# Layer 1 attention front end: query/key chunks projected one step earlier, and another order of SyncE's transfers

## The diff under test

- `slot`: chunk i/2 + 2 is normed and transposed in even slots and projected, split and stored in the following odd slot (before: normed in odd slots, projected in the next even one). For chunk 2 that is slot 1 where it was slot 2, for chunk 3 slot 3 where it was slot 4. Within a slot, SyncE's own entries move: the load of V to its head, the load of the context to its tail, and `stack0` ahead of the stores of the split.
- Prologue: chunk 1 is normed, projected and split ahead of slot 0 (before: projected in slot 0), its stack loads are issued there too, and so are the later weights (`wload0`), all ahead of the load of the first V tile. Expert weights 0 and 1 are loaded after slots 0 and 1 (before: after slots 2 and 3). The folding of the tree's weights (16 matmuls) moves behind the projections of chunk 1, and the bias row behind chunk 1's norm.
- Chunk 1 has its own buffers for the split parts, in space where expert weights come later.

```diff
 def slot(i):
-    chunk = i // CH + (2 if i % CH else 1)
+    chunk = i // CH + 2
     odd, even = ((i % CH == p) * (chunk < NCH) for p in (1, 0))
     tiles, sides = range(CH * chunk, CH * (chunk + 1)), (2 * chunk, 2 * chunk + 1)
+    of("vload0", i)
     of("max0", i, True)
     of("norm1", i - 3)
     of("neg0", i)
     of("exp0", i - 1, True)
-    order += [("norm0", 0, j) for j in tiles] * odd
+    order += [("norm0", 0, j) for j in tiles] * even
     of("ctx0", i - 2)
     of("leafT0", i - 1)
     of("llow0", i - 1)
-    order += [("qk0", 0, u) for u in sides] * even
+    order += [("qk0", 0, u) for u in sides] * odd
     of("clow0", i - 2)
     if i + 1 >= TB - CH:
         of("stack0", i + 1)
     of("vg0", i + 1)
     of("turn1", i - 3)
-    order += [("turn0", 0, j) for j in tiles] * odd
+    order += [("turn0", 0, j) for j in tiles] * even
     of("pv0", i - 1)
-    of("cload0", i - 1)
-    order += [("split0", 0, u) for u in sides] * even + [("low0", 0, j) for j in tiles] * odd
+    if CH <= i < TB - 2 * CH:
+        of("stack0", i + CH)
+    order += [("split0", 0, u) for u in sides] * odd + [("low0", 0, j) for j in tiles] * even
...
     of("tree0", i + 1)
-    of("vload0", i + 1)
-    if CH <= i + CH < TB - CH:
-        of("stack0", i + CH)
+    of("cload0", i - 1)
...
 def orders():
-    alone = enter(first) + [("weights0", 0, 0)] + low(first) + [("weights0", 0, 1)]
-    alone += [("qk0", 0, 0), ("qk0", 0, 1), ("split0", 0, 0), ("split0", 0, 1), ("weights0", 0, 2)] + [("stack0", 0, j) for j in first]
-    alone += [("vg0", 0, 0), ("tree0", 0, 0), ("vload0", 0, 0), ("stats0", 0, 1)] + enter(range(CH, 2 * CH)) + low(range(CH, 2 * CH))
+    second = range(CH, 2 * CH)
+    alone = enter(first) + [("weights0", 0, 0)] + low(first) + [("qk0", 0, 0), ("qk0", 0, 1), ("split0", 0, 0), ("split0", 0, 1)]
+    alone += [("stats0", 0, 0)] + enter(second) + low(second) + [("weights0", 0, 1), ("qk0", 0, 2), ("qk0", 0, 3)]
+    alone += [("stack0", 0, j) for j in first] + [("split0", 0, 2), ("split0", 0, 3), ("fold", 0, 0)]
+    alone += [("vg0", 0, 0), ("tree0", 0, 0), ("stats0", 0, 1)] + [("stack0", 0, j) for j in second] + [("wload0", 0, 0)]
     for i in range(OWN + 2):
-        alone += slot(i) + ([("wload0", 0, 0)], [], [("wload", 0, 0)], [("wload", 0, 1)], [], [])[i]
+        alone += slot(i) + ([("wload", 0, 0)], [("wload", 0, 1)], [], [], [], [])[i]
...
-        parts0 = [take([CH, Q4, 3, KD, UT], BF16) for _ in range(2)]
+        parts0 = [[take([CH, Q4, 3, KD, UT], BF16) for _ in range(2)]]
...
+        free[0] = experts_at
+        parts0.append([take([CH, Q4, 3, KD, UT], BF16) for _ in range(2)])
...
 # SyncE, stack0
                     if ch == 1:
-                        sp.wait_ge(s["low_done"], 2)
+                        sp.wait_ge(s["folds_read"], 1)
...
                     elif n == 1:
-                        sp.wait_ge(s["low_done"], 2)
+                        sp.wait_ge(s["folds_read"], 1)
                         for to in range(CH, 2 * CH):
                             copy_rows(to, s["rows_copied2"])
...
 # ScalarE, qk0
-                    if ch >= 1:
+                    if ch >= 2:
                         act.wait_ge(s[("partsq_stored", "partsk_stored")[side]], 16 * ch)
+                    elif ch == 1:
+                        act.wait_ge(s["split_ready"], n - 1)
...
 # ScalarE, WH (expert weights overwrite chunk 1's parts)
+                    if n == 0:
+                        act.wait_ge(s["partsq_stored"], 2 * 16)
+                        act.wait_ge(s["partsk_stored"], 2 * 16)
```

More of the change, by code:

```diff
@@ L266 @@
 ORDER = ALONE + BESIDE + LAST + END
-LAST_READ = {"turn0": "xlow_ready", "qk0": "qk_whole", "vg0": "tanh_done", "max0": "m0_maxed", "negT0": "nr0_ready",
+FOLDS = 4
+LAST_READ = {"fold": "folds_read", "turn0": "xlow_ready", "qk0": "qk_whole", "vg0": "tanh_done", "max0": "m0_maxed", "negT0": "nr0_ready",
              "exp0": "e0_ready", "pv0": "c0_evac", "leafT0": "llow_ready", "out0": "x2_done",
@@ L285, in share_banks @@
             if event[0] in LAST_READ:
[L286 to L289, removed]
+                taken = [ring[(turn + k) % len(ring)] for k in range(FOLDS if event[0] == "fold" else 1)]
+                turn += len(taken)
+                bank[event] = taken[0]
+                before[event] = [last[n] for n in taken if n in last]
+                last.update((n, event) for n in taken)
+                assert taken == list(range(taken[0], taken[0] + len(taken)))
             elif event in KEPT:
@@ L449, in build @@
             "own_loaded rows_copied1 rows_copied2 const_done zeros_ready pick_ready fold_done high_done low_done "
-            "rest_done brow_loaded bsum_ready blow_ready bias_ready consts_ready ones_ready raw0 raw1 ehigh_done elow_done "
+            "folds_read rest_done brow_loaded bsum_ready blow_ready bias_ready consts_ready ones_ready raw0 raw1 ehigh_done elow_done "
             "d_step p_step "
@@ L554, in _ @@
                     sp.dma_start(scr_qk0[ch, side].rearrange("j c a d h b t -> (d h) (j c a) (b t)"),
-                                 parts0[side].rearrange("p j c a b t -> p (j c a) (b t)")).then_inc(s[("partsq_stored", "partsk_stored")[side]], 16)
+                                 parts0[ch == 1][side].rearrange("p j c a b t -> p (j c a) (b t)")).then_inc(s[("partsq_stored", "partsk_stored")[side]], 16)
                     if n == 1:
@@ L654, in _ @@
             power(0, CH, 1)
-            pool.wait_ge(s["blow_ready"], 1)
-            G.dma_start(bias_r[1:2, :], blow.bitcast(F32)).then_inc(s["bias_ready"], 16)
             for i in range(2):
                 G.memset(V0[i], 1.0).then_inc(s["ones_ready"], 1)
-            power(CH, CH, 2)
             step.did(G.memset(mask_q[:, :], 0.0))
@@ L695, in _ @@
             for kind, g, n in ORDER:
-                if kind == "stats0":
+                if kind == "stats0" and n == 0:
+                    power(CH, CH, 2)
+                elif kind == "stats0":
                     power(OWN, OWN, 3)
+                elif kind == "weights0" and n == 1:
+                    pool.wait_ge(s["blow_ready"], 1)
+                    G.dma_start(bias_r[1:2, :], blow.bitcast(F32)).then_inc(s["bias_ready"], 16)
                 elif kind == "stats1":
@@ L781, in _ @@
                 event = (kind, g, n)
-                if kind == "stats0":
+                if kind == "stats0" and n == 0:
+                    dve.wait_ge(s["x1_loaded"], 16)
+                    variances(CH, CH, CH)
+                elif kind == "stats0":
                     dve.wait_ge(s["others_loaded"], 16)
@@ L794, in _ @@
                 elif kind == "split0":
-                    side = n % 2
+                    ch, side = divmod(n, 2)
                     dve.wait_ge(s["qk_evac"], n + 1)
-                    to = [parts0[side][:, :, :, PART_AT[side][p], :, :].rearrange("p j c k t -> p (j c) (k t)") for p in range(3)]
+                    to = [parts0[ch == 1][side][:, :, :, PART_AT[side][p], :, :].rearrange("p j c k t -> p (j c) (k t)") for p in range(3)]
                     whole = XF0[side].rearrange("p j c k t -> p (j c) (k t)")
@@ L806, in _ @@
                     low(w0_r[:, 1, :, 0:2 * D], w0_s[:, :, 0:2 * D], w0_r[:, 0, :, 0:2 * D]).then_inc(s["low_done"], 1)
-                    dve.wait_ge(s["x1_loaded"], 16)
-                    variances(CH, CH, CH)
                 elif kind == "weights0" and n == 1:
@@ L816, in _ @@
                     low(blow, braw[:, 0:4 * D], bias_r[0:1, :]).then_inc(s["blow_ready"], 1)
-                elif kind == "weights0" and n == 2:
+                elif kind == "fold":
                     dve.wait_ge(s["high_done"], 4)
-                    low(rq_r[:, 1, :, :], PS[:, 0:2, 0:D], rq_r[:, 0, :, :])
-                    low(lw_r[:, 1, :, :], PS[:, 2:4, 0:D], lw_r[:, 0, :, :]).then_inc(s["low_done"], 1)
+                    at = BANK[event]
+                    low(rq_r[:, 1, :, :], PS[:, at:at + KD, 0:D], rq_r[:, 0, :, :])
+                    low(lw_r[:, 1, :, :], PS[:, at + KD:at + 2 * KD, 0:D], lw_r[:, 0, :, :]).then_inc(s["folds_read"], 1)
                 elif kind == "weights0":
@@ L962, in _ @@
                     act.wait_ge(s["qk_whole"], n + 1)
-                    A.copy(parts0[side][:, :, :, PART_AT[side][0], :, :].rearrange("p j c k t -> p (j c) (k t)"),
+                    A.copy(parts0[ch == 1][side][:, :, :, PART_AT[side][0], :, :].rearrange("p j c k t -> p (j c) (k t)"),
                            XF0[side].rearrange("p j c k t -> p (j c) (k t)")).then_inc(s["qk_evac"], 1)
@@ L971, in _ @@
                     A.copy(bias_r[0:1, :], braw[:, 0:4 * D]).then_inc(s["high_done"], 1)
-                elif kind == "weights0" and n == 2:
+                elif kind == "fold":
                     act.wait_ge(s["fold_done"], 1)
-                    A.copy(rq_r[:, 0, :, :], PS[:, 0:2, 0:D])
-                    A.copy(lw_r[:, 0, :, :], PS[:, 2:4, 0:D]).then_inc(s["high_done"], 1)
```

(11 more changed lines are left out.)

## What the kernel has to compute

```
x  = L0_attn_x                                  # (4, 1024, 256)
xn = layernorm(x)
x  = x + attention0(xn) + tree_ffn0(xn)
xn = layernorm(x)
x  = x + causal_attention1(xn) + moe_ffn1(xn)

attention0: qkv = xn @ W_qkv + b; 16 heads of 16; scores = einsum('bshd,bsgd->bshg', q, k) / 4
            softmax over g (the heads of the same token), context @ W_out + b_out
tree_ffn0:  gate = sigmoid(xn @ Wq.T @ routers.T); 255 nodes give 256 leaf probabilities;
            (leaf_prob @ leaf_values) @ Wout.T + b
moe_ffn1:   softmax router, top 2 of 8 experts, and 2 shared blocks of 256 hidden units
```

## The kernel as it stood

| what | value |
|---|---|
| time, median of 3 runs | 374.56 us (374.56 to 375.25) |
| the profiled execution | 374.37 us, span 372.6 us (slowest core) |
| PE (TensorE) busy | 295.3 us, 79% |
| DVE (VectorE) busy | 222.2 us, 60% |
| ACT (ScalarE) busy | 170.8 us, 46% |
| POOL (GpSimd) busy | 116.8 us, 31% |
| DMA | 81408 packets, 39.09 MB, 58037 of them under 512 B |
| store of a half chunk, scr_qk<-piece | x8, 384.0 KB, 7.0 us from issue to landing |
| load of a stack part, piece<-scr_qk | x16 of 192.0 KB, 3.9 us; x16 of 128.0 KB, 4.1 us |
| granted TensorE clock, mean of this core | 0.903 of full speed |

### One profiled run, no edit

One profiled execution on the slowest core, in us unless ns is written; L12 is line 12 of the kernel. 1 busy time (PEld: TensorE's weight loads), 2 busy tenths in 40 slices (PEclk: granted clock), 3 DMA queues, 4 the chain that ended last, 5 costly groups with the idle time before them and its releaser, 6 DMA issues.

```text
span 372.6 us, 6132 instructions; the slowest of 8 cores (365.3 to 372.6 us)
## 1 busy us (share of the span) xinstructions
PE 295.3 (79%) x2228; PEld 223.0 (60%) x2228; DVE 222.2 (60%) x466; ACT 170.8 (46%) x322; POOL 116.8 (31%) x207
## 2 busy tenths in 40 slices
PE   1354690978297639999999999998988889898984
PEld 0353690968296629878887888955654344444353
DVE  4173380677269636475388598489675858676023
ACT  3051162475057415164554466324135647565760
POOL 4043144005433571447166663335350000000000
PEclk9995696698889857899999999999999989999996
DMA  8548898759886999305253436980006700000001
GB/s 154 103 90 179 141 111 192 174 100 117 200 159 143 153 203 213 69 6 141 73 124 114 113 106 193 184 270 30 0 0 125 149 2 4 0 2 0 2 2 56
DMA packets 81408, 39.09 MB, mean 105 GB/s; under 512 B 58037, under 2 KB 76090, under 8 KB 80994
## 3 DMA queue, kind: packets, MB, share of 16 engines
q1 hardware_dynamic: 78850, 34.99, 46.2%
q10 hardware_dynamic: 2304, 3.67, 4.1%
q0 software_dynamic: 224, 0.03, 0.1%
HBM read 29.32 MB, written 9.22 MB: 103 GB/s over the span
## 4 chain that ended last, share of the span: by engine, by line
PE 51%; DVE 14%; DMA 13%; issue 8%; SPq 6%; ACT 6%; POOL 1%; ACTq 1%; POOLq 0%
PE PS L1114 25%; DMA scr_qk<-piece 6%; PE PS L1313 5%; PE PS L1276 4%; PE PS L1300 4%; DVE nmp L903 3%; PE PS L1172 3%; DMA piece<-scr_qk 3%; DVE piece L733 2%; DMA piece<-scr_c 2%; SPq L524 2%; DMA piece<-in_b_o 2%; SPq L543 2%; PE PS L1191 2%; ACT piece L959 1%
## 5 line engine op out<-in xcount | busy, mean ns | idle before, releaser
L1114 PE MATMUL PS<-xb,piece 128*128 128x512 f32 (+1 forms) x336 | 81.0, 389 | 7.8 <-DVE xb L733 7.5
L903 DVE TENSOR_REDUCE nmp<-PS 128x1 f32<-128x512 f32 (+1 forms) x96 | 53.5, 596 | 27.6 <-PE PS L1279 25.1
L1114 PEld LDWEIGHTS PS<-xb,piece 128*128 128x128 f32 x336 | 59.3, 207 | 17.9 <-DVE xb L733 7.9
L1094 ACT ACTIVATE piece<-PS 128x1024 f32<-128x1024 f32 (+3 forms) x64 | 42.5, 706 | 19.6 <-PE PS L1303 11.1
L1114 PE MATMUL PS<-piece,piece 128*128 128x512 f32 (+1 forms) x216 | 44.9, 351 | 0.0
L1172 PE MATMUL PS<-piece,piece 104*128 104x128 bf16 x128 | 16.8, 296 | 31.6 <-DMA piece<-scr_qk 22.0
L832 DVE TENSOR_REDUCE nm<-PS 128x4 f32<-128x512 f32 x32 | 20.0, 684 | 34.6 <-PE PS L1172 34.6
L720 POOL TENSOR_TENSOR piece<-piece,piece 128x512 fp32r<-128x512 f32 x20 | 30.1, 1505 | 32.9 <-ACT piece L1060 32.9
L1114 PEld LDWEIGHTS PS<-piece,piece 128*128 128x128 f32 x216 | 34.3, 191 | 4.8
L1172 PEld LDWEIGHTS PS<-piece,piece 104*128 104x128 bf16 x128 | 14.0, 121 | 33.2 <-issue 24.8
L1276 PE MATMUL PS<-piece,piece 103*128 103x512 bf16 (+1 forms) x96 | 31.7, 356 | 1.7 <-DVE nmp L903 1.5
(11 more groups left out here) (150 smaller groups left out, 527.2 us busy)
## 6 DMA issues: line engine op xcount, KB each, us to landing
scr_qk<-piece SPq DMA_DIRECT2D x8, 384.0 KB, 7.0
piece<-scr_qk SPq DMA_DIRECT2D x16, 192.0 KB, 3.9
piece<-in_w_gate SPq DMA_DIRECT2D x10, 256.0 KB, 3.9
piece<-in_w_up SPq DMA_DIRECT2D x10, 256.0 KB, 4.3
piece<-in_w_down SPq DMA_DIRECT2D x10, 256.0 KB, 4.8
piece<-scr_qk SPq DMA_DIRECT2D x16, 128.0 KB, 4.1
piece<-scr_v SPq DMA_DIRECT2D x8, 256.0 KB, 3.9
piece<-scr_cmb ACTq DMA_DIRECT2D x8, 256.0 KB, 3.5
```

The lines of the kernel that those rows point to most:

```text
L903: V.tensor_reduce(nmp[:, hh, i, part:part + 1], PS[:, BANK[event], 0:a_width(i, part)], AX.X, ALU.max).then_inc(s["a_maxed"], 1)
L1094: A.activation(PT[n % 2][:, 2 * p:2 * p + 2, 0:w], PS[:, 2 * p:2 * p + 2, 0:w], ACT.Exp, scale=SCALE).then_inc(s["p_ready"], 1)
L1114: last = M.matmul(to, left(a, k), right(z, k), start=start and n == 0, stop=stop and n + 1 == len(passes))
```

## Timing with the edit

The edit cost 2.1% of the run time.

The kernel became slower: 382.87 us (382.29 to 385.15, 4 runs) against 374.9 us for the kernel before, a ratio of 1.0214 with a 95% interval of 1.018 to 1.0247. That is 8 us more where 13 us less had been forecast. Some executions of any of these kernels fall in a slower state, in which cores show a lower granted clock; every ratio here leaves them out.

What follows compares the result with a forecast made beforehand. From 40 to about 150 us the query and key chunks' trip through memory was taken as the bound; 7.3 us (tile 4) plus 8 us (tile 6) gave 15.3 us, less 3 us for crowded transfers: 362 us, within 354 to 371.

Steps and rivals of the forecast that it cites:

- the kernel stood still for the chunks' trip through memory: From 40 to about 150 us: TensorE idles 9.67, 7.29 and 9.4 us before tiles 2, 4 and 6, about 26 us.
- these waits were all on the chain that ends last: The about 26 us before tiles 2, 4 and 6 all lie on the chain of waits; the second layer moves up accordingly.
- the waits before tiles 4 and 6 would vanish: Before tile 4 the 7.3 us wait vanishes; before tile 6 nearly all does, 8 of 9.4 us.
- their size could be entered as time won: The waits before tiles 4 and 6, 7.3 and 8 us, count as 15.3 us less time.
- moving SyncE's entries would cost little: In the transfers: 3 us taken off the 15.3 us gain, as transfers press together and landings lengthen.
- 3 us for transfers that press together: Deduction from the 15.3 us gain; before tile 6 the DMA share is already 1.09 at 203 GB/s.
- tile 2 would start near 66 us as before: At tile 2 little gain: chunk 1's projection of about 3.3 us precedes tile 0, and the first V load queues later.
- The other side: Transfers are the limit, waits return behind V and context loads, tile 0 starts some 3 us later: near 377 us; slower 0.08.
- the change adds no work: Whole kernel: the change adds and removes no work, only starts each chunk's projection a step, about 14 us, sooner.

## Review

### Why the prediction was wrong

The forecast was 362 us (354 to 371), with 0.88 for faster; measured were 382.87 us against 374.9, ratio 1.0214.

**The main cause.** The kernel after is slower because of the order in which SyncE, which issues nearly all transfers of the first layer and walks one list in order, now takes them; the largest part that was singled out is the context loads, which now come last in their slot. With the same work and the same bytes and all of SyncE's order put back, the kernel after had a ratio of 1.0008 to the kernel before, no loss at all, where it has 1.0214. With the context loads alone put back right behind the weighting by V it had 1.0097, so they are 1.2 of the 2.1 points. They also cost by themselves: in the kernel before, with its context loads alone moved behind the stack loads, the stores and the loads of V, the time was 387.11 against 374.08 us, though that place is later than theirs in the kernel after.

The mechanism is in the trace of the kernel after: tile 2's context was stored from 106.2 us, its load was issued at 112.3 us, behind a stack load and two stores of query and key parts, ScalarE stood 7.8 us for it, and the next tile's context could be taken out of PSUM and stored only behind that. Only the loads of tiles 0, 1 and 2 have more ahead of them than before. The lateness is then handed on: the output projections of tiles 2, 3 and 4 open 14.4 and 15.2 us after one another (122.17, 136.54, 151.74 us), each behind a wait of 3.5 to 6.5 us. The rest of the loss, from 1.0097 to 1.0008, went away when the V loads, the later weights, the two experts and two stack loads were put back too; which of them it was is open, but for the first V load, which alone changed nothing that can be measured (1.019).

**That the kernel stood still for the chunks' trip through memory** was right: TensorE idled 9.67, 7.29 and 6.42 us before tiles 2, 4 and 6. The prediction took 9.4 for the last, by counting all idle time of the 12 us before it; 3.22 us of that were a wait before an output projection.

**That these waits were all on the chain that ends last** was wrong for tile 4. Between 94 and 109 us that chain goes not through TensorE but from SyncE's issues to a context load and VectorE (kernel before):

```profile
99.82 7.09 DMA piece<-scr_c
...
106.94 0.96 DVE piece L842
```

**That the waits before tiles 4 and 6 would vanish** was right: none before tile 4 and 0.63 us before tile 6 in the kernel after.

**That their size could be entered as time won** (7.3 and 8 us, 15.3 in all) is the first step that failed. Even with SyncE's old order, the earlier projection was worth nothing (1.0008), and only 0.5% with the later weights loaded ahead of the stack loads of tiles 2 and 3 as well (0.995). Other waits lay beside the ones removed. One is the context's trip: in the kernel before, whose output projections' input came for the most part while TensorE stood for the stack, 0.92 and 3.22 us stand before output projections; with the stack's waits gone it is 3.24, 2.47 and 3.10 us even in the old order. The second is the later weights: in the old order, where tile 2 started over 5 us sooner, ScalarE stood 13.30 us for them. When they were loaded ahead of the stack loads this wait fell to 1.14 us and 9.06 us stood before tile 2 again. The third is the clock, below.

**That moving SyncE's entries would cost little** is the second. The sum has 3 us for transfers that press together and nothing for their order; the order cost the 8 us (1.0214 against 1.0008 with the same bytes). A half chunk's store did go from 7.0 to 8.3 us, but what counts is which transfer goes first.

**That tile 2 would start near 66 us as before**, although the V load is queued behind the stack and the weights: the queue was read rightly and priced at nothing. The V load was issued at 61.64 us, not at 48.03, TensorE stood 13.29 us for it, and tile 2 started at 70.4 us (median of the cores, 65.0 before). But this wait did not set the time, as the run with only that load put back shows (1.019).

**The other side** was named with 377 us and 0.08: the transfers themselves are the limit, the waits come back behind V and context loads, now last in the queue, and tile 0 starts some 3 us later. The middle part is what happened. The first did not, as the same bytes in the old order cost nothing, and tile 0's first matmuls started at 40.9 us (median) against 40.0. Its 3 us were no reading of the list, so that it lay nearer to the measured time is in part luck.

**That the change adds no work** was true in instructions, not in time: TensorE was busy 302.1 us, before 295.3 (the slowest cores). The clock accounts for it: with the busy time of each microsecond weighted by its granted clock the sums are 273.9 and 273.7 us. In the longest low stretch of the kernel after it worked through 11.00 of 11 us at a granted clock of 0.50:

```profile
152.00:163.00 11.00, 11.00 (x48) 9.95 (x47) 2.30 (x6) 1.50 (x4) 4.56 (x17) 0.50 0.58 96
```

In the kernel before the clock was at 0.50 from 130 to 142 us, but TensorE had only 5.6 us of work there (0.84 and 4.74), the rest being the wait before tile 6. At half the speed 11.0 us of work cost about 5.5 us and 5.6 us about 2.8, so by this estimate the stretch costs 2.7 us more. The kernel with all of SyncE's order put back has it too (12.30 us of work between 140 and 153 us at 0.50) and is no slower than the kernel before, so these 2.7 us are not what the order cost; they are part of why the earlier projection gained nothing. The Trainium skill's page "TensorE: Matmul & The Clock Gate", in its section "HAM oscillation — how this bites in real kernels", tells of matmuls that follow a wait for transfers and so run at the lower clock, after each wait again. The trace agrees: 24 matmuls of the logits took 5.26 us behind a wait of 3.63 us for the context, and 2.93 us in the kernel before, where the output projection just ahead of them had not waited.

The page "DMA: Bandwidth & Descriptors" of the Trainium skill, in its section "Issuing engines are not separate DMA queues", says that issuing from another engine saves only the issuing engine's own time, usually little beside the transfer, since all transfers interleave on the same 16 DMA engines. The runs here moved transfers within one issuing queue, and their order was worth 8 us, where the context load that came late took 3.24 us to issue. Whether the context loads would do better from another engine's queue was not tried.

### What to carry to other kernels

Where one queue issues the transfers of several chains in order, put the transfer first whose arrival the next one of its kind depends on (here the context: store, load, cast, next store), and let those with a step of slack stand behind it; lateness in such a ring is handed on from step to step.

Before a wait is counted as won, look for what arrives during it, and whether it is on the chain that ends last. Here the context's arrival, the later weights and the low clock all lay beside the waits for the stack, and took their place when these were gone. Judge by starts of later tiles, not by the sum of waits removed.

### What the runs showed of the hardware

The place of a low-clock stretch mattered, not only its length: by the estimate above the same 0.50 cost about 2.8 us where it lay over a wait (5.6 us of work in 12 us) and about 5.5 us where it lay over dense work (11.0 of 11 us).

An issue on SyncE is not always short: in the kernel after the context load in slot 3 held the queue for 3.24 us and the two stores ahead of it for 4.18 us, while the same load took 0.36 us with the context loads put ahead of them. In the kernel before, the eight context loads took 0.37 to 5.32 us each to issue.
